# Turning the probability rows of two steps with one transposing transfer

**Profile.** The page is one execution under the profiler, slowest core; times in us unless marked ns, Lnnn a source line. Parts: engine busy times, 40 slices in busy tenths (PEclk is TensorE's granted clock), DMA queues, the critical chain, the costliest instruction groups (busy, mean ns, idle before and its releaser), DMA issues.

```text
span 2278.1 us, 34474 instructions; the slowest of 8 cores (2268.1 to 2278.1 us)
## 1 busy us (share of the span) xinstructions
PE 2221.9 (98%) x10240; PEld 1002.4 (44%) x10240; DVE 1426.9 (63%) x3000; ACT 1310.1 (58%) x2318; POOL 77.8 (3%) x137
## 2 busy tenths in 40 slices
PE   6999999999999999999999999999999999999995
PEld 2444444444444444444444444444443344444442
DVE  2366666666666666666666666666676666777766
ACT  3466666666666666666666666666777712222222
POOL 0000000000000000000000000000000110000000
PEclk9999999999999999999999999999999999999997
DMA  9578656666667676676766766656569983333332
GB/s 306 137 121 140 113 107 120 118 111 116 125 113 128 112 123 108 123 120 118 129 110 112 122 120 117 107 107 112 111 130 192 202 258 107 111 111 111 111 109 77
DMA packets 659669, 291.93 MB, mean 128 GB/s; under 512 B 635680, under 2 KB 635680, under 8 KB 653472
## 3 DMA queue, kind: packets, MB, share of 16 engines
q1 hardware_dynamic: 642384, 216.98, 46.4%
q0 software_dynamic: 17104, 72.75, 17.1%
HBM read 157.16 MB, written 33.42 MB: 84 GB/s over the span
## 4 chain that ended last, share of the span: by engine, by line
PE 79%; DVE 11%; issue 3%; ACT 3%; DMA 2%; SPq 1%; DVEq 0%; ACTq 0%
PE psP L317 46%; PE psS L343 19%; PE psO L357 9%; PE psS L675 2%; ACT dump L738 2%; DVE tf L885 2%; DVE xr L890 2%; DVE f L888 2%; DVE sm L854 1%; PE psS L317 1%; DMA xst<-xT 1%; DMA dt<-p 1%; DVE tf L870 1%; DVE qb L872 1%; DVE xr L852 1%
## 5 line engine op out<-in xcount | busy, mean ns | idle before, releaser
L439 ACT ACTIVATE p<-psS 128x1024 bf16<-128x1024 f32 x1024 | 1048.1, 1024 | 576.9 <-PE psS L343 566.9
L317 PE MATMUL psP<-xw,wr 128*128 128x512 bf16 x4896 | 1222.5, 380 | 19.5 <-DVE wr L480 19.5
L317 PEld LDWEIGHTS psP<-xw,wr 128*128 128x128 bf16 x4896 | 479.2, 98 | 599.8 <-issue 25.1
L343 PE MATMUL psS<-qk 128*128 128x512 bf16 x2048 | 610.2, 380 | 9.3 <-ACT p L439 9.2
L452 DVE CAST qk<-psP 128x512 bf16<-128x512 f32 x245 | 168.7, 688 | 307.9 <-PE psP L317 307.8
L475 DVE TENSOR_TENSOR p<-p 128x2048 bf16<-128x2048 bf16 x249 | 305.1, 1225 | 26.3 <-DVE p L473 0.5
L343 PEld LDWEIGHTS psS<-qk 128*128 128x128 bf16 x2048 | 199.9, 98 | 254.3 <-issue 16.8
L357 PE MATMUL psO<-dt,vv 128*128 128x512 bf16 x1008 | 258.7, 379 | 0.0
L738 ACT ACTIVATE dump<-xr 128x1024 bf16<-128x1024 f32 (+1 forms) x68 | 68.2, 1003 | 261.3 <-DVE xr L890 248.9
L468 DVE TENSOR_SCALAR p<-p,rr 128x2048 bf16<-128x2048 bf16 x249 | 187.7, 754 | 27.6 <-DVE rr L465 1.5
L473 DVE TENSOR_SCALAR p<-p,gg 128x2048 bf16<-128x2048 bf16 x249 | 187.6, 753 | 26.9 <-DVE gg L470 0.5
(11 more groups left out here) (107 smaller groups left out, 944.9 us busy)
## 6 DMA issues: line engine op xcount, KB each, us to landing
wr<-wqkv POOLq DMA_DIRECT2D x75, 512.0 KB, 6.6
out<-xr SPq DMA_DIRECT2D x15, 1024.0 KB, 3.9
xst<-xT SPq DMA_DIRECT2D x12, 1024.0 KB, 10.2
xr<-x SPq DMA_DIRECT2D x12, 1024.0 KB, 4.9
wob<-wo POOLq DMA_DIRECT2D x16, 512.0 KB, 9.8
osc<-ot SPq DMA_DIRECT2D x63, 128.0 KB, 2.8
xw<-wob POOLq DMA_DIRECT2D x12, 512.0 KB, 5.4
oc<-osc SPq DMA_DIRECT2D x12, 512.0 KB, 5.7
```

What stands on the lines that cost most here:

```text
L317: mm = te.matmul(bank, wr[:, (i % WSLOTS) * 2048 + c * 128:(i % WSLOTS) * 2048 + (c + 1) * 128], xw[:, tb * 8192 + c * 512:tb * 8192 + (c ...
L343: mm = te.matmul(psS[k % 2][:, n * 512:(n + 1) * 512], q, qk[h % 2][:, k0:k0 + 512], start=True, stop=True)
L439: sc.activation(out, psS[k % 2][:], AF.Exp, scale=INV_SQRT_HD, accum_out=acc[:, (s % 4) * 4 + j:(s % 4) * 4 + j + 1]).then_inc(sEXP, 1)
```

**Starting point.**

| what | value |
|---|---|
| time, median of 3 | 2284.38 us (2281.44 to 2295.16) |
| profiled execution, its time | 2280.28 us |
| profiled execution, span of its slowest core | 2278.1 us |
| PE (matmul) busy | 2221.9 us, 98% |
| VectorE, ScalarE busy | 1426.9 us (63%), 1310.1 us (58%) |
| matmuls with V (psO<-dt,vv, in the steps) | 1008, 379 ns each |
| chain that ended last | PE 79%, DVE 11%, issue 3%, ACT 3%, DMA 2% |
| DMA, mean | 128 GB/s |

**Task.**

```python
attn1 = softmax(q1 @ k1.T / scale)          # per head: 2048 x 2048
attn2 = softmax(q2 @ k2.T / scale)
out = (attn1 - lam * attn2) @ v             # 16 heads of 128
x = layernorm(x + out @ o_w.T)
x = layernorm(x + ffn_int8(x))
```

**Change tried.** One transfer for each two steps, issued after the odd one, with 128x4096 as its source. The turned blocks of 128x128 lie in dt by step and then by tile of keys, where they lay by tile of keys and then by step, so that the product with V reads its 512 columns as four runs of 128 with a stride of 2048 elements. There are two semaphores in place of four, and ScalarE waits for the transfer of the pair before it writes the slot again.

```diff
-        sDT = sems("sDT0", "sDT1", "sDT2", "sDT3")
+        sDT = sems("sDT0", "sDT1")
...
-            dt = [A(nc.sbuf_tensor("dt0", [128, NT, 512], BF16))]
+            dt = [A(nc.sbuf_tensor("dt0", [128, 4 * NT, 128], BF16))]
...
                 def dtrans(s):
-                    b, j = s // 4, s % 4
+
+                    b, j = s // 4, s % 4 // 2
                     sy.wait_ge(sD, s + 1)
                     if b >= 1:
                         sy.wait_ge(sDT[j], 16 * b)
                     if b >= 2:
                         sy.wait_ge(sPV, b - 1)
                     sy.dma_start_transpose(
-                        out=dt[b % 2][:, :, j * 128:(j + 1) * 128],
-                        in_=p1[:, j * S:(j + 1) * S]).then_inc(sDT[j], 16)
+                        out=dt[b % 2][:, j * 2 * NT:(j + 1) * 2 * NT, :],
+                        in_=p1[:, j * 2 * S:(j + 1) * 2 * S]).then_inc(sDT[j], 16)
...
                 for s in range(NSTEP):
-                    dtrans(s)
+                    if s % 2 == 1:
+                        dtrans(s)
...
                 def pv(b, kt):
                     if kt == 0:
-                        for j in range(4):
+                        for j in range(2):
                             te.wait_ge(sDT[j], 16 * (b + 1))
...
-                                   vv[h % 2][:, kt, :], dt[b % 2][:, kt, :],
+                                   vv[h % 2][:, kt, :], dt[b % 2][:, kt::NT, :],
...
                         if j == 0 and s >= 4:
-                            sc.wait_ge(sDT[s % 4], 16 * (s // 4))
+                            sc.wait_ge(sDT[s % 4 // 2], 16 * (s // 4))
```

More of the change, by code:

```diff
@@ L204, in build_program @@
             qk.append(A(nc.sbuf_tensor("qk1", [128, 4 * S], BF16)))
-            dt = [A(nc.sbuf_tensor("dt0", [128, NT, 512], BF16))]
+            dt = [A(nc.sbuf_tensor("dt0", [128, 4 * NT, 128], BF16))]
             p1 = A(nc.sbuf_tensor("p1", [128, 4 * S], BF16))
-            dt.append(A(nc.sbuf_tensor("dt1", [128, NT, 512], BF16)))
+            dt.append(A(nc.sbuf_tensor("dt1", [128, 4 * NT, 128], BF16)))
             vv.append(A(nc.sbuf_tensor("vv1", [128, NT, 128], BF16)))
@@ L654, in pv @@
                     for kt in range(NT):
-                        mm = te.matmul(O0, vv[1][:, kt, :], dt[b % 2][:, kt, :],
+                        mm = te.matmul(O0, vv[1][:, kt, :], dt[b % 2][:, kt::NT, :],
                                        start=(kt == 0), stop=(kt == NT - 1))
```

**Effect.** Change in run time: +1.6%.

The changed kernel takes 2322.72 us (median of four runs, 2321.74 to 2323.43) against 2284.2 us before: a ratio of 1.0164, 95% interval 1.0135 to 1.0194, or 38.5 us slower. Some executions are longer whatever the kernel, with the cores of a die at a lower granted clock, and every time and ratio from here on leaves those out. The profiled execution took 2322.69 us, its slowest core a span of 2321.2 us, where the cores of before had 2268.1 to 2278.1 us.

What follows compares the result with a forecast made beforehand. TensorE, busy 98% of the span, was taken as the bound. Late transfers beside weight loads (12 us) plus the last head (10 us) summed to +22 us, giving 2306 us, range 2277 to 2345.

Steps and rivals of the forecast that it cites:

- a deadline: Attention's probabilities: the even step's slot is released only with the odd step's rows, yet rewritten four steps later; +22 us.
- The read in four runs is priced at nothing: Product with V: its moving operand is read in four runs, matmuls unchanged in number and size; no cost.
- Lands in 7 to 8.5 us alone, 11 to 13 beside a load: The doubled transfer: in time alone, but 1 to 2 us late beside a weight load that stretches its issue.
- about 45 collisions: Some three of five weight loads in a head fall beside a transfer, about 45, of which perhaps 10 cost something.
- The 9.3 us of room: Even step's slot: from the odd step's sum, 2.8 us into the next step, until the slot is wanted at 1027.3.
- The check by the first queue's busy time: First DMA queue: 46.4% of the span over some 290 transfers and loads, about 3 us of data each.
- Some 1.3 us more before TensorE feels it, ten collisions that cost 12 us: Attention steps: slack beyond the 9.3 us; of about 45 loads falling beside transfers perhaps 10 cost something, 12 us.
- The last head: 10 us more: Last head: shorter steps and heavier loads, where ScalarE already waited three times; 10 us more.
- The way to the other side: Larger transfer is cheaper per row, lands within the slack even beside a load and relieves the last head; 2278 us.

**Why the prediction was right, and where it was off.**

The prediction was that the change is slower, by a deadline: 22 us, 2306 us in 2277 to 2345. It came out slower by 38.5 us, at 2322.7 us, by that mechanism. The size was not foreseen: the sum is 16 us short, the range reaches from no loss to one of 61 us, and "slower by over 1%" had 0.48 against 0.45 for "within 1%", little better than an even bet.

- **The cause.** One transfer for two steps releases the even step's slot a step later than two transfers do, and ScalarE, which rewrites it, waits: 88.3 us on the slowest core, 8.6 before. What shows it: the new layout with single transfers took 0.9992 of the time before; two single transfers, both issued late and both waited for, made ScalarE wait 97.1 us and took 1.0236, without any large transfer; with six slots in place of four the waits of heads 0 to 14 were gone and those heads took what they took before, to the tenth of a us; with four slots and large transfers in heads 1 to 13 alone the ratio was 1.0023, so head 0 and the two last heads bring most of the loss; and in the last head, with six slots, leaving out the large transfers brought the mean core from 18.2 to 4.7 us above before, though the time of the slowest core went only from 1.0063 to 1.0053. In the last head, then, the cause is shown by the mean core alone, and the six slots cost something of their own there (3.0 us on the mean core, some 12 on the slowest), which stays unexplained.
- **"The read in four runs is priced at nothing."** Right: 379 ns a matmul in all kernels, and the layout alone costs nothing.
- **"Lands in 7 to 8.5 us alone, 11 to 13 beside a load."** Nearly right alone, too long beside a load. The slot of a block's first step is wanted soonest after its transfer is issued; heads 1 to 14 have 56 such transfers. On the slowest core 44 of them share their time with a load or two of GpSimd (about 45 collisions were forecast); they land in 8.6 us in the median and up to 14.8, and only ten of them take 11 us or more; the other 12 land in 6.8 in the median. The 9.3 us of room, from a transfer's issue until its slot is wanted, were read rightly from the timeline. The check by the first queue's busy time was not: it reckoned with some 290 transfers and loads, where SyncE issued 421, and 1057 us over 290 would be 3.6 us each and not 3; the sum did not rest on it.
- **"Some 1.3 us more before TensorE feels it, ten collisions that cost 12 us."** Too little room, and on the slowest core nearly the right cost, by luck: heads 1 to 13 lost 9.5 us on the slowest core, 5.4 on the mean one. The room was read from a plain step, with pieces of 1.5 us, but the slot that is wanted soonest is mostly that of a step with a product, where TensorE has 2.37 us of work a piece: a wait of 3.07 us there left its scores 2.37 us apart. What goes beyond some 3 us stays: the longest wait in the middle, 6.04 us in head 4, lengthened its two steps from 15.5 to 18.1 us. On the slowest core six waits make 8.8 of the 9.5 us.
- **The term that was missing: head 0, +10.3 us.** Its weight loads come in a burst of four and one, and a transfer issued among them took 21.4 us to land, 10.89 us of wait. Such a burst is in the timeline of before too, but I had read only one stretch at 1010 us and took it for all:

```profile
171.32 2.65 POOL L228 DMA_DIRECT2D wr<-wqkv  x4 [17.20 <-PE psS L343]
```

- **Head 14, not in the sum either,** gave another 4.2 us; a plain step of it lasts 4.75 us and not 6.04, by the starts of the exps before, so the room is less.
- **"The last head: 10 us more."** The right place, undersized: +15.0 us to its last step and +1.3 us to the last product. Together head 0, head 14 and what the last head took beyond 10 us are 21 us that the sum did not have, and the middle's 12 us are 5.4 on the mean core. Giving the last head more slots did not mend it; the product with V waited in ScalarE's place.
- **The way to the other side** was that a larger transfer is cheaper per row. Its landing is, 6.7 us at least against twice 4.3, though not the time of the DMA engines (1058 us of the first queue against 1057), but what counts is when the first row's slot comes free, and that got later.

The Trainium skill, on the page "DMA: Bandwidth & Descriptors", section "Rules for kernel authors", advises to coalesce many small transfers into one large one, and says that under 64 KB one pays mostly overhead. The transfers here are no such case, with 512 KB each before the change (128x2048 in bf16). The trace has a shorter landing per row all the same, 6.7 us against twice 4.3; it also shows what the rule does not weigh, a buffer that is held longer. The same section says to issue a DMA early and to wait on its semaphore late. This change does the first half the other way round, a step later for the even rows, and ScalarE's waits went from 8.6 to 88.3 us.

**What to carry to other kernels.**

Before joining transfers, work out when each buffer that they read is wanted again, and hold the landing of the joined one against it in the worst stretch (the burst at the start, the stage with short steps), not in a quiet one. Count the room by what the next engine has left to do in just the step that waits: here a wait of 3.07 us cost nothing beside pieces of 2.37 us, and one of 10.89 us, in a plain step, cost 11.7 us (head 0 took 115.3 us on that core, 103.6 before). More buffers mend it only if the next reader of the data has time as well; in the last head with six slots the wait moved from ScalarE to TensorE.

**What the hardware showed that was not expected.**

In the long waits TensorE's granted clock fell to the lower level of 1.2 GHz and stayed there beyond their end: by the trace's clock records from 191.9 to 202.2 us, where ScalarE's wait ended at 196.26, and from 1779.1 to 1789.4 us, where it ended at 1783.61. That fits the 11.7 us that the wait of 10.89 us cost, but no run tests it by itself. Windows of the kernel after around the waits in head 0, head 7 and the last head (window; its length, then busy us of PE, PEld, DVE, ACT and POOL, the mean granted clock, the DMA share, GB/s):

```profile
170.00:186.00 16.00, 16.00 (x76) 7.28 (x75) 9.85 (x23) 9.31 (x17) 3.18 (x5) 1.00 0.86 129
186.00:196.00 10.00, 2.27 (x11) 0.83 (x9) 2.96 (x5) 0.00 (x0) 0.00 (x0) 0.80 1.15 166
196.00:206.00 10.00, 8.48 (x29) 3.43 (x30) 3.82 (x9) 6.44 (x12) 0.00 (x0) 0.69 0.70 116
930.00:942.00 12.00, 12.00 (x57) 5.47 (x56) 5.96 (x12) 6.87 (x13) 0.00 (x0) 1.00 0.77 123
1772.00:1784.00 12.00, 3.38 (x16) 1.34 (x14) 3.86 (x9) 1.51 (x3) 0.53 (x1) 0.80 1.22 216
1784.00:1794.00 10.00, 7.39 (x22) 2.48 (x23) 3.44 (x9) 7.98 (x16) 0.71 (x1) 0.73 0.81 171
```

Where TensorE was busy for 2.27 us of 10 the mean clock was 0.80, and in the next 10 us it was 0.69, that is 2.4 GHz for part of them and 1.2 GHz for the rest; the wait of head 7, which TensorE did not feel, left it at 1.00. In the two windows of waiting the DMA share is above 1 (1.15 and 1.22), which may mean that the DMA engines were full while the transfer was awaited; that is not shown. Issuing grew more than in proportion: 4.99 us in the median for a transfer of two steps, 2.00 for one of a single step in the kernel before.
